# Moving VectorE's value products from the fifth to the ninth tile of a head, and the node degrees one head later

### What is the reference?

```python
seq = (x @ W_seq).reshape(N, H, DH)                     # N = 2048, H = 16, DH = 32
score1 = jnp.einsum('nhd,d->hn', seq, a1)
score2 = jnp.einsum('nhd,d->hn', seq, a2)
scores = leaky_relu(score1[:, :, None] + score2[:, None, :], negative_slope=0.2)
attn = softmax(scores + (1.0 - adj)[None] * -65500.0, axis=-1)
hidden = jnp.einsum('hij,jhd->ihd', attn, seq).reshape(N, 512)
x = layernorm(x + elu(hidden @ W_out + b_out))
# second layer: A = (adj + adj.T) * 0.5 + I, deg = A.sum(1), dinv = deg ** -0.5
# x = layernorm(x + adj @ (dinv[:, None] * A * dinv[None, :]) @ x)
```

### Which lines change?

`prep(h + 1)` is called in the ninth tile (j = 8) of a head instead of the fifth (j = 4). In `att_tile` it stands behind the calls of the sums, so from head 3 on it comes behind the front additions (j = 5), the back additions (j = 6), scaling (j = 7) and the reciprocals (j = 8). `lone_nodes()` is called in head 4 at j = 14 instead of head 3 at j = 15.

```diff
-    AT_PREP, AT_HIGH, AT_LOW, AT_HID = 4, 10, 12, 13
+    AT_PREP, AT_HIGH, AT_LOW, AT_HID = 8, 10, 12, 13
@@
-                if h == ROW_HEAD + 1 and j == NT - 1:
+                if h == ROW_HEAD + 2 and j == NT - 2:
                     lone_nodes()
```

### Where does the old version spend its time?

The page is one execution under the profiler, slowest core; times in us unless marked ns, Lnnn a source line. Parts: engine busy times, 40 slices in busy tenths (PEclk is TensorE's granted clock), DMA queues, the critical chain, the costliest instruction groups (busy, mean ns, idle before and its releaser), DMA issues.

```text
span 720.5 us, 22350 instructions
## 1 busy us (share of the span) xinstructions
PE 699.9 (97%) x10059; PEld 583.5 (81%) x10059; DVE 584.8 (81%) x1008; ACT 440.7 (61%) x352; POOL 120.0 (17%) x148
## 2 busy tenths in 40 slices
PE   7999999999999999999999999999999999999995
PEld 5877999899999999999999997444444444888884
DVE  4558999999999999999999983877767554687774
ACT  1578999999899999999999982433333321100000
POOL 1201020000211102113000001565314210011010
PEclk9999999999999999999999999999999999999998
DMA  9994424213533444334111122897129900010101
GB/s 336 416 416 166 139 61 135 84 44 72 87 69 64 70 76 84 67 67 65 54 53 40 48 63 58 151 200 132 44 42 159 150 1 0 1 60 34 55 31 58
DMA packets 33348, 71.18 MB, mean 99 GB/s; under 512 B 3044, under 2 KB 14052, under 8 KB 31076
## 3 DMA queue, kind: packets, MB, share of 16 engines
q1 hardware_dynamic: 24736, 51.64, 20.9%
q0 software_dynamic: 8240, 17.84, 17.0%
q10 hardware_dynamic: 276, 0.26, 0.1%
HBM read 77.86 MB, written 8.65 MB: 120 GB/s over the span
## 4 chain that ended last, share of the span: by engine, by line
PE 66%; ACT 14%; DVE 7%; issue 6%; DMA 4%; SPq 1%; POOL 1%; POOLq 0%; DVEq 0%; ACTq 0%
PE bank L677 19%; PE bank L815 13%; ACT RZ L894 12%; PE bank L787 12%; PE bank L678 10%; PE bank L749 8%; PE bank L757 4%; DVE RZ L1173 2%; DMA RZ<-in_L_gnn_W_seq_dram 2%; DMA RZ<-s_rows_dram 1%; ACT RP L872 1%; DVE RP L1085 1%; DVE RP L1108 1%; DVE RG L1187 1%; SPq L377 1%
## 5 line engine op out<-in xcount | busy, mean ns | idle before, releaser
L677 PE MATMUL bank<-RP,RG 128*128 128x132 f16 (+1 forms) x4096 | 366.4, 222 | 5.8 <-DVE RP L1108 3.1
L677 PEld LDWEIGHTS bank<-RP,RG 128*128 128x128 fp8e4 x4096 | 364.2, 98 | 7.6 <-DVE RP L1108 4.5
L678 PE MATMUL bank<-RP,MT 128*128 128x66 f16 (+1 forms) x4096 | 365.9, 194 | 0.0
L678 PEld LDWEIGHTS bank<-RP,MT 128*128 128x128 fp8e4 x4096 | 364.3, 98 | 0.2
L894 ACT ACTIVATE RZ<-RZ,TAB 128x2048 fp8e4<-128x2048 f32 x167 | 320.6, 1993 | 3.8 <-DMA RZ<-s_rows_dram 3.0
L1183 DVE TENSOR_TENSOR RG<-RZ,MT 128x512 int32<-128x512 int32 x167 | 113.7, 684 | 6.5 <-ACT RZ L894 5.2
L1173 DVE TENSOR_SCALAR RZ<-RZ,TAB 128x2048 int8<-128x2048 f32 x89 | 114.0, 1281 | 2.2 <-DMA RZ<-s_rows_dram 2.2
L1187 DVE TENSOR_TENSOR RG<-RZ,MT 128x512 int32<-128x512 int32 x89 | 61.8, 694 | 0.0
L749 PE MATMUL bank<-RZ 128*128 128x512 f32 x128 | 57.9, 594 | 0.7 <-ACT RZ L930 0.7
L787 PE MATMUL bank<-RG,RP 128*128 128x512 f16 x256 | 55.7, 379 | 0.0
L560 POOL TENSOR_TENSOR rstd<-vps,mhalf 128x1 f32<-128x1 f32 x32 | 25.9, 809 | 152.9 <-DVE vps L1337 152.9
(11 more groups left out here) (156 smaller groups left out, 776.6 us busy)
## 6 DMA issues: line engine op xcount, KB each, us to landing
RG<-in_adj_t_dram SPq DMA_DIRECT2D x16, 1024.0 KB, 8.2
RZ<-s_rows_dram SPq DMA_DIRECT2D x60, 256.0 KB, 3.3
seq_copy_dram<-SEQ SPq DMA_DIRECT2D x8, 528.0 KB, 4.7
RZ<-in_x_dram SPq DMA_DIRECT2D x16, 256.0 KB, 3.7
RP<-in_adj_p_dram POOLq DMA_DIRECT2D x8, 512.0 KB, 8.2
RP<-in_adj_tp_dram POOLq DMA_DIRECT2D x8, 512.0 KB, 12.3
out_dram<-RG SPq DMA_DIRECT2D x16, 256.0 KB, 2.0
RQ<-in_x_t_dram SPq DMA_DIRECT2D x2, 1024.0 KB, 13.6
```

The source lines that it names most:

```text
L677: mm(pb[b][:, c:c + 4 * d], step, both, start=(j == 0 and at == 0), stop=(j == NT - 1), skip_group_check=True)
L678: last = mm(pb[b][:, c:c + 4 * d].rearrange("p (e c d) -> p e c d", e=2, c=2)[:, :, 1, :], mask, edge, start=False, stop=(j == NT - 1), sk ...
```

### How long did it take before?

| | us |
|---|---|
| median of 3 runs | 724.72 (724.56 to 724.93) |
| profiled execution | 722.31 |
| its span | 720.5 |
| TensorE matmul busy | 699.9 |
| VectorE busy | 584.8 |
| ScalarE busy | 440.7 |
| step on a 128x2048 tile, ScalarE, mean of one | 1.99 |
| step on VectorE, mean of one | 1.28 |

### Faster or slower?

Run time went up by 1.4%.

The changed kernel takes 734.00 us (median of 4 runs, 732.78 to 735.30) against 724.64 us (722.73 to 724.93): the ratio is 1.0139, with a 95% interval of 1.0123 to 1.0155. It is 9.4 us slower.

What follows compares the result with a forecast made beforehand. TensorE was taken as close to full in the sixteen heads. About 1 us lost per pair, 4 to 5 us in all, less 0.5 us for degrees and some unseen slack, made a 3.4 us loss: 728.1 us, range 723.0 to 730.5.

Steps and rivals of the forecast that it cites:

- the odd head's slip: In odd heads, ScalarE's operand copy starts 1.3 us later behind the products, cancelling the 1.3 us taken out ahead of VectorE's additions.
- four or five pairs: In the attention heads, about 1 us is left over as loss in each pair concerned, 4 to 5 us in all.
- 2.3 to 2.4 us late at its front move: ScalarE's lateness after the odd copy slips 1.3 us and the even copy waits 1.0 us more; 1.38 us to spare.
- a gain of 0.5 us: Node degrees leave the path ahead of head 4's additions, giving back about 0.5 us.
- for slack that I don't see: An unsized deduction from the 4 to 5 us loss, beside 0.5 us for the degrees, leading to 3.4 us.
- The strongest way to the other side: ScalarE's slack absorbs the copy's wait, TensorE's 2.1 us waits vanish, degrees give 0.5 us: 722.2 us; faster by over 0.2%: 0.22.

### Why was the prediction wrong?

The main cause of the 9.4 us is a wait that the change made. ScalarE's copy of the next head's operands (L865) needs the products, and at the ninth tile VectorE makes them 1.4 to 2.2 us after ScalarE is ready to copy. ScalarE works in order, so its steps, VectorE's masks and the front additions behind them come late, and TensorE waits. The copy waited 25.4 us in the kernel after, and TensorE 13.1 us for the additions, before 3.1. With the copy moved two tiles later in the changed kernel (and VectorE's second operands, which need it, one tile), the copy waited 1.3 us and the kernel took 720.1 us; with the same moves and the products at their old place it took 722.4 us, and 722.0 us without these moves, so the later copy is no gain in itself. With the products alone at the ninth tile and the node degrees where they were, the kernel took 734.2 us: the loss comes from the products, but for some 0.65 us (below) that the time doesn't resolve.

**The mechanism was forecast, and is shown.** I had written that the products get in ScalarE's way, that the odd head's slip cancels what is taken out of the path to TensorE, and that the rest is lost in each pair. From ScalarE's move of the front banks in head 11 (its front move) to VectorE's front additions in head 12 it was 25.57 us, before 25.35 us: the 1.32 us of products taken out ahead of the additions were paid back by a wait of 1.36 us of head 11's copy.

The Trainium skill, Perfetto Trace Analysis, section "DVE / Act Engine Instruction", says that the reported time of an instruction begins when it executes, behind its wait for semaphores. The traces agree: the copy takes 1.09 us with a wait of 3.73 us ahead of it and 1.07 to 1.10 us with none. Such a wait shows in these timelines in the bracket of an instruction, as idle time before it, and not in its duration.

**The term that failed is the number of pairs and the loss in them: "four or five pairs" of "about 1 us".** I put the loss at 3.4 us. Between the front moves of head 1 and head 15, seven pairs of heads, 11.71 us were lost, and 0.95 us came back behind them.

- *Heads 1 and 2 weren't in the sum.* There VectorE's front additions stood ahead of the products before the change too (j = 3 and 4, the products at j = 4), so that the move takes nothing off the path and only adds waits of the copy, of 2.09 and 1.60 us in the trace. The pair from head 1 to 3 went from 47.36 to 51.00 us. With the products of these two heads alone put back the kernel took 731.75 us, about 2 us less, and that stretch 47.36 us again. It wasn't 3.6 us less, as the copy of head 3 then waited 3.73 us instead of 2.20.
- *A pair from head 9 on loses 1.27 to 1.36 us, not 1.0.* I had ScalarE 2.3 to 2.4 us late at its front move, against a slack of 1.38 us. The copies of head 9 and 10 waited 1.36 and 1.86 us, 3.22 in all, where I had 1.3 and 1.0. I had missed 0.51 us of idle time before the even head's back move. It was used up as well: 3.22 - 0.51 = 2.71 us late, less 1.38 gives 1.33 us, which is what the pairs show. But the missed idle time doesn't make the difference, for ScalarE then only comes sooner to the even head's copy and waits longer for the same products. The size that was off is when these are ready: the even head's copy started 24.81 us after the odd head's, where my times give 24.5 (products ready at 310.9, against a copy at 285.1 + 1.3). What made VectorE these 0.3 us later isn't shown.
- *The two pairs from head 5 to 9 lose 2.19 us each.* In their odd heads VectorE was late for a reason of its own, and the copy waited 2.02 and 2.22 us there, against 1.36 in heads 9 and 11. In head 5 it was the node degrees: with them back at the end of head 3, the copy waited 1.36 us and the pair lost 0.66 us less. I had counted the degrees as a gain of 0.5 us: alone they gave 0.62 us in the trace of the heads, but in the changed kernel they cost 0.65 us. In head 7 the trace points to five small operations at the end of head 6: they take 0.87 us, and the copy waits 0.86 us more. They stand there before the change too, and no run moved them.
- *The deduction "for slack that I don't see" had no row behind it.* There was such slack in one pair: from head 3 to 5, ScalarE had idled 1.61, 0.59 and 1.94 us ahead of its bank moves, and 4.04 us of waits cost nothing there (-0.21 us). The other six pairs lost 1.27 to 3.64 us each.

**The strongest way to the other side was open, but not with the copy where it stood.** I gave 722.2 us if ScalarE's slack absorbed the copy's wait. It didn't: it took 14.7 of 25.4 us. With the wait removed, the kernel took 720.1 us (copy two tiles later) and 720.8 us (products at the sixth tile), and TensorE's matmuls waited 0.9 and 0.6 us for the additions instead of 3.1. A pair of heads from head 9 on took 45.5 us in both, instead of 45.8.

The Trainium skill, Perfetto Trace Analysis, section "Optimization Strategy", advises to find the gaps on the engine that one optimises for and to determine what instruction they wait for. In the traces TensorE's gaps ahead of L677 are released by the front additions (L1108), 3.1 us before the change and 13.1 us after. Here the same question, put again to each releaser, leads to the cause: from the additions to the steps that VectorE waited for (L894, 13.5 us), and from the steps to the copy that waited for the products (L865 for L1085, 25.4 us).

### What carries over to other kernels?

Before an operation is moved behind a critical one, look for its own reader: it has a latest place as well as an earliest, and here the sixth tile was within both and the ninth wasn't. Here three engines, each nearly full in the heads, worked in order, and a late operand on ScalarE delayed VectorE, which had made it, and TensorE. To size such a loss, sum the new waits per period and subtract every idle stretch of the waiting engine in that period, not only the one at its end; and mind that an engine which comes earlier waits longer for the same operand (3.73 us instead of 2.20 in head 3). And go through the first and special iterations one by one: heads 1 and 2, whose order differs from the others', had the largest loss of any pair.

### What did the runs show of the hardware that I had not expected?

The start of the kernel varies by some 2 us, and not with the place of the products. ScalarE's front move in head 1 started at 91.22 us before and 93.46 after, but also at 91.38 with the products alone at the ninth tile and at 93.83 with them at the sixth. The difference arises in the first matmuls. TensorE's windows before, and after (us, busy us and matmuls, granted clock, DMA share, GB/s):

```profile
10.00:12.00 2.00, 2.00 (x11) 1.00 0.98 409
12.00:14.00 2.00, 2.00 (x11) 1.00 1.03 389
```

```profile
10.00:12.00 2.00, 2.00 (x6) 1.00 1.02 423
12.00:14.00 2.00, 2.00 (x6) 1.00 1.00 387
```

In these 4 us 12 matmuls ran in the kernel after and 22 in the kernel before, though the granted clock reads 1.00 (the 2.4 GHz level) in both. What makes them slow isn't shown. The two profiled spans lie 13.0 us apart and the heads only 11.71 - 0.95 = 10.8 us, as 2.2 us of the difference lie ahead of head 1.

The times agree with such a start that comes and goes: the four runs of the changed kernel lie at 732.8, 733.2, 734.8 and 735.3 us, those of the kernel before at 722.7, 724.6, 724.7 and 724.9 us. That these two levels are the two starts was not traced. If they are, like compared with like gives a loss of 10.3 us at either level, near the 10.8 us of the heads, and the medians' 9.4 us mixes them.
